# Front of a four-stage block: step-size exponential ahead of a weight copy, GpSimd waits for two sets of tiles, selector copied in two parts

**Profiler page.** One profiled execution on the slowest core, in us unless ns is written; L12 is line 12 of the kernel. 1 busy time (PEld: TensorE's weight loads), 2 busy tenths in 40 slices (PEclk: granted clock), 3 DMA queues, 4 the chain that ended last, 5 costly groups with the idle time before them and its releaser, 6 DMA issues. The chain is left out here.

```text
span 408.1 us, 5273 instructions
## 1 busy us (share of the span) xinstructions
PE 285.1 (70%) x1750; PEld 220.2 (54%) x1750; DVE 358.2 (88%) x543; ACT 175.6 (43%) x280; POOL 177.9 (44%) x125
## 2 busy tenths in 40 slices
PE   4967994235959997988898865378591088885860
PEld 3546464113759987988898743266240046653550
DVE  2998895999999995999799999999899977998625
ACT  2559266360862663874676620034315024443300
POOL 3453650881434342242434283165017773258750
PEclk9988985555898998999999965589596579998795
DMA  7834910015104561742731131020001141002228
GB/s 225 274 127 162 265 14 2 26 64 193 55 0 154 207 218 66 256 168 93 259 104 51 42 114 51 1 79 0 2 0 46 45 105 39 2 22 73 81 68 276
DMA packets 36251, 41.09 MB, mean 101 GB/s; under 512 B 4168, under 2 KB 31873, under 8 KB 36226
## 3 DMA queue, kind: packets, MB, share of 16 engines
q1 hardware_dynamic: 33986, 35.51, 27.5%
q0 software_dynamic: 2240, 5.26, 3.8%
HBM read 31.56 MB, written 9.72 MB: 101 GB/s over the span
## 5 line engine op out<-in xcount | busy, mean ns | idle before, releaser
L1277 DVE TENSOR_TENSOR_SCAN early<-early 128x1024 f32<-128x1024 f32 x27 | 61.7, 2284 | 0.0
L577 PE MATMUL psum<-bc,sel 96*128 96x512 bf16 x64 | 27.8, 443 | 32.4 <-DVE early L1284 20.7
L671 PE MATMUL psum<-xdT,ring 128*128 128x160 f32 x256 | 46.0, 306 | 4.5 <-ACT hT L1010 4.3
L684 PE MATMUL psum<-hT,ring 128*128 128x160 f32 x256 | 47.0, 310 | 2.6 <-ACT xdT L1014 2.4
L1284 DVE TENSOR_TENSOR early<-psum,early 128x1024 f32<-128x1024 f32 x32 | 38.7, 1210 | 7.4 <-PE psum L586 6.6
L586 PE MATMUL psum<-identf,early 128*128 128x128 f32 x256 | 40.3, 310 | 5.9 <-DVE early L1284 5.9
L671 PEld LDWEIGHTS psum<-xdT,ring 128*128 128x128 f32 x256 | 40.0, 194 | 6.0 <-ACT hT L1010 4.8
L586 PEld LDWEIGHTS psum<-identf,early 128*128 128x128 f32 x256 | 36.4, 163 | 10.5 <-DVE early L1284 6.3
L684 PEld LDWEIGHTS psum<-hT,ring 128*128 128x128 f32 x256 | 39.5, 197 | 3.9 <-ACT w13T L940 2.8
L1269 DVE TENSOR_TENSOR early<-psum,du 128x1024 f32<-128x1024 f32 x32 | 38.8, 1214 | 0.0
L1663 POOL TENSOR_TENSOR wv<-wv,wm 128x1024 f32<-128x1024 f32 x10 | 21.3, 2134 | 36.4 <-DVE wm L1255 32.1
(11 more groups left out here) (272 smaller groups left out, 664.7 us busy)
## 6 DMA issues: line engine op xcount, KB each, us to landing
ring<-in_L_ffn_wi_dram SPq DMA_DIRECT2D x8, 1024.0 KB, 8.1
ring<-in_L_ffn_wo_dram SPq DMA_DIRECT2D x8, 1024.0 KB, 6.8
wraw<-in_L_ffn_w_dram SPq DMA_DIRECT2D x7, 512.0 KB, 3.7
early<-in_L_ffn_w_dram SPq DMA_DIRECT2D x5, 512.0 KB, 3.4
ring<-chosen_out SPq DMA_DIRECT2D x8, 256.0 KB, 5.1
routed<-zeros SPq DMA_DIRECT2D x1, 1290.0 KB, 16.6
dispatched<-zeros SPq DMA_DIRECT2D x1, 1280.0 KB, 5.5
expert_rows<-erow SPq DMA_DIRECT2D x5, 256.0 KB, 2.2
```

Of the source, the lines that this page charges most:

```text
L577: nc.tensor.matmul(bank, sel[:, n if which == "B" else NS + n, :], bc3[:, h * HALF:(h + 1) * HALF], start=True, stop=True).then_inc(bc_v.f ...
L671: mm = nc.tensor.matmul(hidden.bank[:, j * CAP:(j + 1) * CAP], ring_wi[e % 2][:, c, i * P:(i + 1) * P], xdT[:, c, e * CAP:(e + 1) * CAP], ...
L684: mm = nc.tensor.matmul(outputs.bank[:, c * CAP:(c + 1) * CAP], ring_wo[e % 2][:, k, c * P:(c + 1) * P], hT[:, e % 2, k, :], start=(k == 0 ...
L1277: v.tensor_tensor_scan(flat(hst[s % 2]), flat(dA[s % NDA]), flat(dbu[s % 2]), 0.0, ALU.mult, ALU.add).then_inc(scan_done, 1)
```

**Timings so far.**

| | us |
|---|---|
| time, median of 3 | 408.42 (407.8 to 409.87) |
| profiled execution, its own time | 410.16 |
| its span | 408.1 |
| mean granted TensorE clock | 0.83 |
| DVE busy | 358.2 (88%) |
| PE busy | 285.1 (70%) |
| ACT busy | 175.6 (43%) |
| POOL busy | 177.9 (44%) |
| DVE busy in 52 to 84 us | 26.5 of 32 |
| DVE busy in 180 to 264 us | 81.1 of 84 |
| first `drive` of the scan loop begins (DVE) | 83.44 |
| third weight pair restored (POOL) | 72.12, for 1.91 |
| eight scatters of tokens (POOL) | 74.21 to 91.33 |
| dispatched rows loaded (two transfers issued, to landing) | 92.8 and 93.2, 3.9 to 5.7 |
| TensorE begins to transpose them | 100.3 |
| selector copy (ACT) | 32.66, for 3.63 |

**Reference program.**

```python
x = x + cross_attention(layernorm(x), ctx, Wq, bq, Wk, bk)   # softmax over 256 channels
x = x + top1_moe(layernorm(x), gate, wi, wo)                 # 8 experts, 160 slots each
x = x + ssm(ctx, layernorm(x), ...)                          # below
x = x + top2_moe(layernorm(x), gate, mxfp8(w13), mxfp8(w2))  # blocks of 32 share a power of two

def ssm(...):
    u = silu(conv(in_proj(ctx)))
    dt_lo, B, C = x_proj(u)
    delta = softplus(dt_proj(dt_lo) + dt_bias)
    # for every position t, 16 states n:
    state = state * exp(delta_t * A) + (delta_t * u_t) * B_t
    y_t = sum_n state * C_t
```

**Patch.** On TensorE `step_sizes` goes in front of `input_states`, half by half, and the four `gate_rows` behind them. On ScalarE `soft(1)` goes in front of the first `last_tap`; the selector copy is cut in two, one half behind the SiLU of `u`, one behind `take_w(1)`; all `take_step_sizes` go in front of the `tokT` copies, and the exponential of the step sizes, the logarithm and the gate's exponential in front of `take_w(1)`. On VectorE `normalize(0)` goes in front of `weight_grids(0)` and `normalize(1)` in front of the first convolution taps; the passes over the step sizes start in front of the gate's chain, and the gate's softmax sum goes behind the product delta * u. GpSimd waits for all normalized tiles before it scales the first pair of weights, and for the first two softmax tiles before it puts it on the grid. The scaled weights and all arithmetic stay as they are.

```diff
@@ -561,14 +561,12 @@
                         mm = nc.tensor.transpose(bank[:, o:o + P], tok[:, 2 * b + t, c * P:(c + 1) * P], identf[:])
                 mm.then_inc(early_a.filled, 1)
 
+            step_sizes(0)
             input_states(0)
+            step_sizes(1)
             input_states(1)
-            gate_rows(0)
-            gate_rows(1)
-            step_sizes(0)
-            gate_rows(2)
-            gate_rows(3)
-            step_sizes(1)
+            for b in range(B):
+                gate_rows(b)
 
 
             def spread(s, which):
@@ -641,7 +639,7 @@
             weights_transposed(2, early_a)
             pe.wait_ge(first_a.emptied, len(first_a.turn))
             pe.wait_ge(bc_ready, 1)
-            pe.wait_ge(sel_ready, 1)
+            pe.wait_ge(sel_ready, 2)
             pe.wait_ge(early_a.emptied, len(early_a.turn))
             pe.wait_ge(early_v.emptied, len(early_v.turn))
             spread(0, "B")
@@ -941,10 +939,10 @@
 
             nc.scalar.copy(ipwT, empty(first_a, "ipwT")[:, 0:EC * P].rearrange("p (c e) -> p c e", c=EC)).then_inc(first_a.emptied, 1)
             soft(0)
+            soft(1)
             act.wait_ge(ld["cb"], 16)
             act.wait_ge(ld["cw"], 16)
             last_tap(0, 0)
-            soft(1)
             last_tap(1, 0)
             K40 = DR + 2 * NS
             src = empty(first_a, "small")
@@ -964,8 +962,6 @@
             last_tap(1, 1)
             take_lnxT(2)
             take_lnxT(3)
-            act.wait_ge(fold_ready, 1)
-            nc.scalar.copy(sel[:], fold[:].unsqueeze(2).to_broadcast([96, 32, P])).then_inc(sel_ready, 1)
             take_attT(2)
             take_attT(3)
             take_w(0, early_a)
@@ -973,6 +969,8 @@
                 uu = u[:, :, h * HALF:(h + 1) * HALF]
                 act.wait_ge(early_v.emptied, early_v.count(f"conv{EC - 1}{h}"))
                 nc.scalar.activation(uu, uu, ACT.Silu).then_inc(u_ready, 1)
+            act.wait_ge(fold_ready, 1)
+            nc.scalar.copy(sel[:, 0:16, :], fold[:, 0:16].unsqueeze(2).to_broadcast([96, 16, P])).then_inc(sel_ready, 1)
             for h in range(NHALF):
                 take_dtlo(h)
 
@@ -984,18 +982,18 @@
                     nc.scalar.activation(pw[:, c, h * HALF:(h + 1) * HALF], src, ACT.Abs, bias=dtb[:, c:c + 1]).then_inc(abs_ready, 1)
                     nc.scalar.activation(pre[:, c, h * HALF:(h + 1) * HALF], src, ACT.Relu, bias=dtb[:, c:c + 1]).then_inc(first_a.emptied, 1)
 
+            take_step_sizes(0)
+            take_step_sizes(1)
             for b in range(B):
-                if b == 2:
-                    take_step_sizes(0)
                 nc.scalar.copy(tokT[:, :, b * S:(b + 1) * S], four(empty(early_a, f"tokT{b}"))).then_inc(early_a.emptied, 1)
-            take_step_sizes(1)
-            take_w(1, early_a)
             act.wait_ge(abs_ready, EC * NHALF)
             nc.scalar.activation(pw[:], pw[:], ACT.Exp, scale=-1.0).then_inc(w_ready, 1)
+            act.wait_ge(w1_ready, 1)
+            nc.scalar.activation(du[:], delta[:], ACT.Ln).then_inc(ln_ready, 1)
             act.wait_ge(shift_ready, 1)
             nc.scalar.activation(r8[1][:], r8[1][:], ACT.Exp).then_inc(gexp_ready, 1)
-            act.wait_ge(w1_ready, 1)
-            nc.scalar.activation(du[:], delta[:], ACT.Ln).then_inc(ln_ready, 1)
+            take_w(1, early_a)
+            nc.scalar.copy(sel[:, 16:32, :], fold[:, 16:32].unsqueeze(2).to_broadcast([96, 16, P])).then_inc(sel_ready, 1)
             take_w(2, early_a)
             for s in range(EARLY + AHEAD):
                 decay(s)
@@ -1297,11 +1295,11 @@
             normed()
             row_max(0)
             row_max(1)
+            normalize(0)
             weight_grids(0)
-            normalize(0)
+            normalize(1)
             dve.wait_ge(ld["cw"], 16)
             other_taps(0, 0, 1)
-            normalize(1)
             row_max(2)
             row_max(3)
             weight_clip(0)
@@ -1345,6 +1343,13 @@
                 return t.unsqueeze(2).to_broadcast([P, TT, E0])
 
 
+            dve.wait_ge(w_ready, 1)
+            dve.wait_ge(first_a.emptied, first_a.count("dt11"))
+            v.tensor_scalar(delta[:], pw[:], 1.0, None, ALU.add).then_inc(w1_ready, 1)
+            weight_clip(2)
+            dve.wait_ge(w1_ready, 1)
+            link(v.scalar_tensor_tensor(pw[:], delta[:], 1.0, pw[:], ALU.subtract, ALU.subtract))
+
             dve.wait_ge(consts, 1)
             lg, sh, val, hot, rk = (r8[i][:] for i in range(5))
             top, low, ssum, prob, pos, slot, keep, tmp = (r1[i][:] for i in range(8))
@@ -1353,9 +1358,7 @@
             first_hot(val, hot, low, lg, top)
             v.tensor_copy(hotb[:], hot).then_inc(hot_ready, 1)
             v.tensor_tensor(sh, lg, wide(top), ALU.subtract).then_inc(shift_ready, 1)
-            dve.wait_ge(w_ready, 1)
-            dve.wait_ge(first_a.emptied, first_a.count("dt11"))
-            v.tensor_scalar(delta[:], pw[:], 1.0, None, ALU.add).then_inc(w1_ready, 1)
+            link(v.tensor_tensor(pw[:], pre[:], pw[:], ALU.subtract))
             src = empty(early_v, "rank0")[:, 0:TT * E0].rearrange("p (t e) -> p t e", t=TT)
             v.tensor_tensor(rk, hot, src, ALU.mult).then_inc(early_v.emptied, 1)
             dve.wait_ge(early_v.emptied, early_v.count("rank0"))
@@ -1367,22 +1370,16 @@
             link(v.tensor_scalar(tmp, keep, -float(FAR), float(FAR), ALU.mult, ALU.add))
             v.tensor_tensor(slot_u[:], slot, tmp, ALU.add).then_inc(slot_ready, 1)
             v.tensor_scalar(from_u[:], slot, float(SLOTS - 1), None, ALU.min).then_inc(slot_ready, 1)
-            weight_clip(2)
-            dve.wait_ge(w1_ready, 1)
-            dve.wait_ge(gexp_ready, 1)
-            link(v.tensor_reduce(ssum, sh, AX, ALU.add))
-            link(v.reciprocal(prob, ssum))
-            link(v.tensor_tensor(w0[:], prob, keep, ALU.mult))
-
-
-            link(v.scalar_tensor_tensor(pw[:], delta[:], 1.0, pw[:], ALU.subtract, ALU.subtract))
-            link(v.tensor_tensor(pw[:], pre[:], pw[:], ALU.subtract))
             dve.wait_ge(ln_ready, 1)
             link(v.tensor_tensor(delta[:], pw[:], du[:], ALU.add))
             for j in range(NDA):
                 ins = v.memset(dA[j].rearrange("p c (b l) -> p (c b) l", b=2)[:, :, 0:1], 0.0)
             ins.then_inc(delta_ready, 1)
             v.tensor_tensor(du[:], delta[:], u[:], ALU.mult).then_inc(du_ready, 1)
+            dve.wait_ge(gexp_ready, 1)
+            link(v.tensor_reduce(ssum, sh, AX, ALU.add))
+            link(v.reciprocal(prob, ssum))
+            link(v.tensor_tensor(w0[:], prob, keep, ALU.mult))
             dve.wait_ge(du_ready, 1)
 
             def expert_rows(first, last):
@@ -1675,8 +1672,11 @@
                 g.tensor_tensor(blocks(w_out[own(j)]), blocks(w_low[own(j)]), spread(wsc[:, j % 2, 1, :]), ALU.mult).then_inc(wq_ready, 1)
 
             inverse_root(0)
+            pool.wait_ge(tok_ready, TT)
             weight_scaled(0)
             for j in range(WEARLY):
+                if j == 0:
+                    pool.wait_ge(att_ready, 2)
                 weight_on_grid(j)
                 weight_off_grid(j)
                 weight_restored(j)
```

**After the run.** Faster: a run takes 2.4% less time than it did.

The kernel after takes 398.64 us, the median of 4 runs (397.79 to 399.51), beside 408.31 us before, the median of 4 runs as well. The ratio is 0.9757 with a 95% interval of 0.9723 to 0.9791: 8.5 to 11.3 us less, 9.9 by the ratio.

What follows compares the result with a forecast made beforehand. VectorE was taken to set the time up to the first scan step and in the scan loop. Terms 5.4 + 4.5 + 1.4 - 1.9 = 9.4 us, some 0.5 lost at the dispatched rows; forecast 399.5 us, range 395.5 to 404.

Steps and rivals of the forecast that it cites:

- VectorE bounds the front: From 10 us to the first scan step at 83.4 us VectorE waits little; what the front loses arrives late there.
- Overlap with GpSimd costs 1.6 + 3.8 us: Early front: new GpSimd waits put adds and scaling behind the normalizing operations and first softmax pair, gaining 5.4 us.
- GpSimd's own chain starts about as late as before.: GpSimd in the early front: despite the new waits no later start, since its add waited for nearly the same moment.
- The exponential, 3.20 us: VectorE's 3.20 us idle goes: step sizes projected first, exponential ahead of the weight copy, ready when the input states' split ends.
- The logits, 1.28 us: VectorE's 1.28 us idle for the gate logits goes, as they come during the pass over the step sizes.
- The held product of eight numbers and its counterpart: Softmax remainder beside GpSimd's restore loses 1.4 us of holding up; restore beside a 2.29 us step-size pass costs 1.9 us.
- The dispatched rows, 0.5 us lost: Rows landed at about 98.9 us, TensorE wanted them at 100.3; with routing only slightly earlier, some 0.5 us is lost.
- the routing moves forward by only 5 to 7 us: Routing ahead of the dispatched rows: comes only about 5 to 7 us earlier, so some 0.5 us is lost.
- The sum: At the first scan step: 5.4 + 4.5 + 1.4 - 1.9 = 9.4 us gained.
- The selector: The split selector copy, 3.63 us on ScalarE, moves into ScalarE's idle time; no gain priced.

**Why the prediction was right, and where its terms were off.**

**The main cause.** The change takes two losses of VectorE out of the front: GpSimd's large operations no longer run beside VectorE's normalizing and softmax passes, and the exponential of the step sizes no longer stands behind a weight copy. The kernel before with just these two (the GpSimd waits together with the order of normalizing and softmax, and the exponential moved up one place) took 398.96 us, and the whole change 398.64, beside 408.3 to 408.6 before. Each alone: the waits and that order, called the early part here, 403.77 us, the exponential 405.12 us, both beside 409.12 before.

**VectorE bounds the front (all that stands ahead of its first scan step), and what it saves there reaches the end.** Right. From the first scan step to the end the profiles have 324.7 us before and 324.0 after. The early part alone gave 3.4 to 6.6 us of time for 4.9 us of front (6.6 by the profiles, less 1.7 that belong to the profiled execution of before, see the sum).

**Overlap with GpSimd costs 1.6 + 3.8 us.** Right: the eight normalizing operations fell from 4.17 to 2.58 us, the softmax pair from 4.45 to 0.62. With the new GpSimd waits taken out of the kernel after, 4.17 and 4.45 us came back and it took 402.61 us in place of 398.64. The Trainium skill, "SBUF — State Buffer", section "Who interferes with whom", says that GpSimd and some VectorE instructions take the same pair of ports, that whichever starts first keeps it for its whole instruction, and that the other stands still. The traces agree: with the add begun 0.03 us ahead, each of the pair's two operations took 2.25 to 2.28 us in place of about 0.3, one beside each of two GpSimd operations of 2.13 us.

**"GpSimd's own chain starts about as late as before."** True by the clock (GpSimd's add began at 19.65 us beside 19.47), and the wrong thing to price. This is the step that the prediction left out of its sum: it put what VectorE pays for the later GpSimd at nothing. VectorE came to the clip of the first weight pair, where it needs GpSimd's result, 5.0 us earlier and waited 1.04 us there, after 0.55 us for ScalarE's first softmax exponential. So the 5.4 us were worth 3.8. With the waits but with the softmax order of before, the wait at the clip was 3.25 us: the moved softmax pairs are what makes the waits cheap.

**The exponential, 3.20 us.** Right in size and place, but the prediction gave two reasons, the step sizes projected first on TensorE and the exponential ahead of the weight copy. The second is enough: that one move in the kernel before removed the wait and 1.9 to 4.4 us of time. In the trace before, ScalarE had written the exponential's last input at 58.7 us and was free at 59.3. Then it waited 5.61 us for TensorE's transposes, which the copy needs, and the exponential came behind the copy:

```profile
64.86 1.01 ACT L940 COPY w13T<-psum 128x1024 bf16<-128x1024 bf16 x1 [5.61 <-PE psum L510]
65.89 1.28 ACT L994 ACT_TABLE_LOAD   x1
67.19 1.91 ACT L994 ACTIVATE hT<-hT 128x2048 f32<-128x2048 f32 x1
```

**The logits, 1.28 us.** Gone as forecast, but the reason given, that they come during the pass over the step sizes, wasn't needed. In the kernel after their products ended at 55.2 us, ahead of that pass (56.93), and with the early part alone, the order behind it as before, VectorE found them ready too. What changed besides is how long the 32 gate products took, before and after:

```profile
57.22 6.74 PE L617 MATMUL psum<-gwT,early 128*128 128x8 f32 x32
```

```profile
51.54 3.64 PE L615 MATMUL psum<-gwT,early 128*128 128x8 f32 x32
```

During them TensorE was granted 0.52 of its clock before, nearly all at the lower of its two levels (1.2 GHz), and 1.00, the upper one (2.4 GHz), after; with the early part alone it was 0.62, and they took 5.81 us. From 55 us until they began TensorE was busy throughout before, and granted 1.00. In the kernel after the new order would have been enough as well: VectorE asks for the logits only at 60.70 us, and products of 6.74 us begun at 51.5 would have ended at 58.3, an estimate from these rows.

**The held product of eight numbers and its counterpart.** The 1.4 us were gained (1.61 to 0.17 us). Against them 1.9 us of holding up were priced on a 2.29 us pass beside GpSimd's restore. That pass began first, at 58.40 us, took 2.27 us and wasn't held; GpSimd's restore of the third weight pair began at 58.55 and took 3.90 us in place of 1.91. GpSimd paid, and on VectorE only a comparison of 64 numbers that fell into the restore's end, 1.31 us in place of 0.22. The term was 1.1, not 1.9: the prediction had the wrong side waiting. The same section of the Trainium skill says that the order of issue decides who is blocked, and the trace agrees in both directions.

**The dispatched rows, 0.5 us lost.** Not seen, and not testable by the times: behind the first scan step the kernel after was 0.7 us shorter, and that part varies by more from profile to profile. The step behind the term, that the routing moves forward by only 5 to 7 us, was short. The first scatter began 6.0 us earlier, but the eight scatters took 14.3 us in place of 17.1, so the rows' loads were issued 8.8 us earlier (84.0 in place of 92.8 us). TensorE reached the rows 10.9 us earlier, and it shows no wait for them.

**The sum.** By the terms as measured: 1.6 + 3.8 - 0.55 - 1.04 + 3.20 + 1.28 + 1.44 - 1.09 = 8.6 us. The front is 10.7 us shorter in the profiles. Of these, 1.7 us are a wait of VectorE for the mixed products of the attention in the profile of before, where TensorE was granted 0.69 of its clock from 38 to 42 us; the same code in another execution had a clock of 1.00 and no such wait. So 9.0 us are left, 0.4 more than the terms give. The forecast was 9.4 us at the first scan step and 399.5 us in all. That it came out so close is in part luck: 1.6 us of waits not priced stand against a hold 0.8 us too dear, a loss of 0.5 us that wasn't seen and small ones.

**The selector.** The prediction gave its move no price, rightly: with the copy whole at its old place the kernel took 398.84 us, with it split 398.64.

**What to carry to other kernels.**

Where VectorE bounds a stretch, look for operations of one shape with two durations, and for the GpSimd operation beside the long one. A wait on GpSimd that costs it little is then worth as much as the hold, if the tiles it waits for are written first: price the wait at the place where VectorE next needs GpSimd's result, counted from VectorE's new, earlier time. And when a long engine queue makes a critical operation late, ask which instruction ahead of it was itself waiting: here one move of one line took away a wait of 3.2 us.

**What was not expected of the hardware.**

- The hold works both ways. A restore on GpSimd that began 0.15 us behind a 2.27 us VectorE pass with two SBUF inputs took 3.90 us in place of 1.91, and then an operation on 64 columns of VectorE took 1.31 us in place of 0.22. A copy out of PSUM and a reduction, just ahead of it and beside the same restore, took 0.23 and 0.22 us, where they took 0.22 each without it.
- The 32 gate products of 8 columns took 6.74 us at a granted clock of 0.52 and 3.64 us at 1.00. With the early part alone they began 3.8 us earlier than in the kernel before with only the exponential moved (counted from the variances), VectorE wanted the logits 3.6 us earlier, and they took 5.81 us in place of 6.89: 1.1 of the 1.28 us that VectorE no longer waited came from their length.
- Two executions of the same code differed by 1.7 us over some 40 us, with a granted TensorE clock of 0.69 in one and 1.00 in the other from 38 to 42 us, at TensorE busy throughout in both. A difference of two single profiles of this size needs the medians beside it.
